# First stage of a fused eight-stage kernel: a reciprocal taken from VectorE to ScalarE's logarithm and exponential, with the next block's scans set before the place where its result is used

## The chip, the cores and the metric

One NeuronCore of a Trainium2 chip runs the whole program in one launch. The metric is the time of one execution on the device in microseconds (us), median of several runs. The engines are called PE (TensorE), ACT (ScalarE), DVE (VectorE), POOL (GpSimd) and SP (the engine that issues DMAs).

## The reference, cut to what matters

The program applies eight residual updates to x of 32 x 64 tokens by 256 channels. The change lies in the first one, a WKV recurrence (k is the normalised x, v is the context):

```
x = x + tanh(g_xattn[0]) * wkv(w, u, layernorm(x), ctx)

step of wkv, with running p, q, o:
    no  = max(o, u + k);  A  = exp(o - no);      E  = exp(u + k - no)
    y   = (A * p + E * v) / (A * q + E)
    no2 = max(w + o, k);  A2 = exp(w + o - no2); E2 = exp(k - no2)
    p, q, o = A2 * p + E2 * v, A2 * q + E2, no2
```

The second update is a mixture of experts (`moe`), the fourth a feed-forward with ternary weights (`ternary`). The others do not enter into this.

## The kernel before, in words

The code is written per engine, by hand: each engine has one list of instructions that it runs in order, and semaphores hold it back. `Chain` (lines 39 to 58) is a helper: `link(ins)` lets the engine wait for its own instruction before it goes on, so that the next one may read what it wrote.

The first stage ("wkv") treats 2048 tokens in 4 blocks of 512. A block lies channel-major, as 128 partitions by 2 x 512 fp32 (1024 per partition). For block b:

- DVE normalises the next block of x (`normalise`: lines 141 to 156), PE turns it (`turn_x`, line 221), ACT copies it out of PSUM as kT (line 248).
- DVE `gaps` (lines 295 to 303): two scans make o (line 299), a small memset (302), and a subtraction makes `gap` (303), which releases `gap_ready`.
- ACT makes the four weights out of `gap` by Relu (256) and Exp (260): first a_new and e_new (the A2 and E2 of the reference), then a_old and e_old (A and E). Each Exp counts up `wkv_exp`.
- DVE multiplies e_new by v (311), runs four scans (313 for p, 315 for q) and makes the denominator a_old * q + e_old (319, 320), in the buffer of `gap`. That releases `den_ready`.
- POOL, on `den_ready`, makes the numerator in three instructions (275, 277, 278) and releases `ev_ready`. DVE makes the reciprocal of the denominator at the same time (322).
- DVE multiplies the two (324, `y_ready`), runs `gaps` of the next block, waits until PE has turned the product back (`turn_y`, line 230), and adds it to x (`residual`, line 173).

The loop of blocks 0 to 2 is a hardware loop, block 3 stands behind it. Beside block 3, ACT prepares the weights of the ternary stage: absolute values (`ternary_abs`, 774), twelve copies of group means out of PSUM (`ternary_means`, 782, in turn with the matmuls of `ternary_sums` on PE, 766), and signs (`ternary_signs`, 790). On PE, `turn_y` of block 3 stands behind `ternary_sums`, which ends with a wait for all twelve copies. The second stage begins with transposes on PE (439) when x is updated, and an ACT copy of them (509).

Of the kernel before, what the change touches and what calls it, by code (L numbers as in the profile page):

```python
# [18 lines left out]
BTOK = BT * P  # L19
# [41 lines left out]
def flamingo_kernel(nc, a, out):  # L61
    ctx = ExitStack()
    with ctx:
# [137 lines left out]
        den_ready = sem("den_ready")  # L201
        y_ready = sem("y_ready")
# [41 lines left out]
        def wkv_scalar(act, link, ph):  # L244
            def block_(b):
                act.wait_ge(wkv_turned, b + 1)
                for c in range(KC):
                    ins = nc.scalar.activation(kT[:, c, :], bank[c][:, :], ACT.Copy)
                ins.then_inc(kT_ready, 1)


                act.wait_ge(gap_ready, b + 1)
                for col, pair in enumerate((((a_new, -1.0), (e_new, 1.0)), ((a_old, -1.0), (e_old, 1.0)))):
                    for buf, sign in pair:
                        for c in range(KC):
# [12 lines left out]
            ternary_means(act)  # L268
            ternary_signs(act)
# [22 lines left out]
        def wkv_vector(dve, link, ph):  # L292
# [12 lines left out]
            def block_(b, last):  # L305
                dve.wait_ge(wkv_turned, b + 1)
                normalise(link, (b + 1) % BLOCKS)
                dve.wait_ge(wkv_exp, 4 * b + 2)
                dve.wait_ge(vT_in, 16 * b + 16)

                link(nc.vector.tensor_tensor(o_sh[:, :, 1:BTOK + 1], e_new, vT, ALU.mult))
                for c in range(KC):
                    nc.vector.tensor_tensor_scan(p_sh[:, c, 1:BTOK + 1], a_new[:, c, :], o_sh[:, c, 1:BTOK + 1],
                                                 0.0, ALU.mult, ALU.add)
                    ins = nc.vector.tensor_tensor_scan(q_sh[:, c, 1:BTOK + 1], a_new[:, c, :], e_new[:, c, :],
                                                       0.0, ALU.mult, ALU.add)
# [12 lines left out]
                residual(0, b, (bank[2], bank[3])).then_inc(x_done, 1)  # L329

            gaps(0)
            with dve.Fori(0, BLOCKS - 1) as b:
                link.enter(b, 6 + LN_LINKS)
                block_(b, False)
# [325 lines left out]
        def conv_scalar(act, link, ph):  # L660
# [14 lines left out]
            for b in range(BLOCKS - 1):  # L675
                results(b)
                fill(b + 1)
                if b == 0:
                    act.wait_ge(gam_ready, 1)
                bit_quantise(link, b)  # L680
# [58 lines left out]
        groups_ready = sem("groups_ready")  # L739
# [12 lines left out]
        def ternary_groups(pool, link):  # L752
# [3 lines left out]
            pool.nop().then_inc(groups_ready, 1)  # L756

        def ternary_sums(pe):


            pe.wait_ge(groups_ready, 1)
# [410 lines left out]
        w2_int = sem("w2_int")  # L1172
        w2_done = sem("w2_done")
# [58 lines left out]
        def attn2_prep_vector(dve, link):  # L1232
# [13 lines left out]
            nc.vector.tensor_scalar(w_int, w_nat, -ROUND, 127.0, ALU.add, ALU.min).then_inc(w2_int, 1)  # L1246
# [14 lines left out]
        def attn2_prep_tensor(pe, ph):  # L1261
            pe.wait_ge(x_done, updated(ph, 0))
            pe.wait_ge(w2_int, 1)
# [8 lines left out]
            ins.then_inc(w2_done, 1)  # L1272

        def attn2_prep_scalar(act):
            act.wait_ge(w2_done, 1)
# [302 lines left out]
        gam_part_ready = sem("gam_part_ready")  # L1578
        gam_done = sem("gam_done")
        gam_ready = sem("gam_ready")  # L1580
# [953 lines left out]
```

## Time and profile before

| | |
|---|---|
| median of 3 runs | 1603.65 us (1602.88 to 1605.0) |
| the profiled execution's own time | 1606.97 us |
| its span in the trace | 1605.2 us |
| PE, DVE, ACT, POOL busy | 79%, 63%, 30%, 20% of the span |
| the wkv stage | from the start to about 127.7 us |
| DVE busy from 41.66 to 69.15 us (one block) | 26.17 of 27.49 us |

The busy shares of the span are averages over eight stages with different limits. The change touches one stage of 8% of the span, so that stage is read from the timeline of its own instructions. The profile names tensors by buffer: all the large ones of this stage are parts of one buffer, `sb_work`, so the line number tells them apart.

### The profile page before, as it was taken

Reading aid. Unit: us, or ns where it says so; the run is one execution under the profiler, and the core shown is the slowest. Engines: PE = TensorE matmul, PEld = TensorE weight load, DVE = VectorE, ACT = ScalarE, POOL = GpSimd, SP = SyncE. Lnnn points to the kernel's source line nnn. Section 1 sums busy time; section 2 is a strip of 40 time slices with the busy share of each in tenths; the row PEclk is TensorE's granted clock in tenths of the full one; section 3 lists DMA queues with packets and bytes.
Section 4 is the critical chain, followed back from the end, with each engine's and each line's share of the span. In section 5 each row is a group of like instructions: output and inputs, shape, how many; then the busy total and the mean of one; then the engine's idle time right before and its main releaser. Section 6 shows DMA issues by size and latency. Waiting matters only on the chain.

```text
span 1605.2 us, 19990 instructions
## 1 busy us (share of the span) xinstructions
PE 1268.8 (79%) x6670; PEld 714.3 (45%) x6670; DVE 1004.4 (63%) x2401; ACT 475.0 (30%) x664; POOL 322.4 (20%) x318
## 2 busy tenths in 40 slices
PE   0127999999979999967777645555898989999997
PEld 0114454545434455645544523222454545456554
DVE  8994453535254346648787799984888888822222
ACT  3462121222103133322332222220454545531110
POOL 2120000000022500014552233334343334000000
PEclk9987999999979999978998766675999999999999
DMA  9100000002000010011011000003232222100001
GB/s 321 32 13 1 0 0 0 0 0 108 1 20 0 0 67 0 0 27 27 2 24 27 0 22 0 0 1 89 87 92 77 88 76 89 41 1 0 0 0 52
DMA packets 67984, 55.75 MB, mean 35 GB/s; under 512 B 24405, under 2 KB 61141, under 8 KB 67669
## 3 DMA queue, kind: packets, MB, share of 16 engines
q1 hardware_dynamic: 67284, 54.73, 11.3%
q8 instruction: 33, 0.54, 0.1%
q10 hardware_dynamic: 640, 0.26, 0.1%
q14 instruction: 27, 0.21, 0.0%
HBM read 39.97 MB, written 14.68 MB: 34 GB/s over the span
## 4 chain that ended last, share of the span: by engine, by line
PE 64%; DVE 19%; issue 11%; ACT 2%; POOL 2%; DMA 1%; DVEq 1%; SPq 0%; POOLq 0%; ACTq 0%
PE banks L1021 7%; PE banks L2034 7%; PE banks L420 6%; PE banks L637 6%; PE banks L416 5%; PE banks L854 3%; PE banks L1028 3%; PE banks L846 3%; PE banks L427 3%; PE banks L431 3%; PE banks L1999 2%; DVE sb_work L1778 2%; PE banks L1346 1%; DVE sb_work L2271 1%; PE banks L1984 1%
## 5 line engine op out<-in xcount | busy, mean ns | idle before, releaser
L2271 DVE TENSOR_REDUCE sb_work<-banks 128x2 f32<-128x512 f32 x256 | 164.7, 685 | 46.1 <-PE banks L1999 43.9
L2143 ACT ACTIVATE sb_work<-banks 128x1024 f32<-128x1024 f32 x128 | 130.9, 1024 | 125.2 <-PE banks L2020 125.1
L537 DVE TENSOR_TENSOR sb_work<-sb_work,banks 128x512 f32<-128x512 f32 x72 | 49.4, 685 | 127.8 <-ACT sb_work L504 127.8
L1459 POOL TENSOR_TENSOR sb_work<-sb_work,sb_consts 128x512 f32<-128x512 f32 x64 | 68.5, 1103 | 248.4 <-ACT sb_work L1403 232.1
L1021 PE MATMUL banks<-sb_work,sb_shelf 128*128 128x512 f32 x256 | 114.9, 594 | 0.0
L420 PE MATMUL banks<-sb_work,sb_shelf 128*128 128x512 f32 (+1 forms) x192 | 93.9, 640 | 8.6 <-DVE sb_work L580 8.6
L504 ACT ACTIVATE sb_work<-banks 128x512 f32<-128x512 f32 x72 | 42.9, 596 | 183.3 <-PE banks L416 116.2
L637 PE MATMUL banks<-sb_work,sb_ctx_nat 128*64 128x512 f32 (+15 forms) x512 | 90.8, 514 | 7.8 <-DVE sb_work L699 7.8
L997 POOL TENSOR_TENSOR sb_late<-sb_w2n 128x1024 f32<-128x1024 f32 x10 | 22.7, 2267 | 366.6 <-DVE sb_work L691 366.0
L1100 DVE TENSOR_TENSOR sb_work<-sb_work,banks 128x512 f32<-128x512 f32 x32 | 22.0, 687 | 113.6 <-ACT sb_work L1086 113.6
L416 PE MATMUL banks<-sb_work,sb_shelf 128*128 128x512 f32 (+1 forms) x192 | 84.9, 593 | 0.0
L2034 PE MATMUL banks<-sb_work,sb_late 128*64 128x256 f32 x512 | 71.5, 401 | 0.3
L1021 PEld LDWEIGHTS banks<-sb_work,sb_shelf 128*128 128x128 f32 x256 | 48.8, 191 | 49.5 <-issue 48.1
L2034 PE MATMUL banks<-sb_work,sb_shelf 128*64 128x256 f32 x512 | 69.7, 393 | 0.1
L1999 PE MATMUL banks<-sb_work 48*128 48x256 bf16 x512 | 58.2, 286 | 13.9 <-DMA sb_work<-scratch 10.9
L854 PE MATMUL banks<-sb_wpr,sb_work 128*128 128x256 f32 x256 | 60.1, 380 | 5.0 <-DVE sb_work L933 5.0
L637 PEld LDWEIGHTS banks<-sb_work,sb_ctx_nat 128*64 128x64 f32 x512 | 36.4, 137 | 61.3 <-issue 45.5
L846 PE MATMUL banks<-sb_work,sb_wgu 128*128 128x512 f16 x256 | 61.5, 387 | 2.5 <-DVE sb_work L915 2.5
L420 PEld LDWEIGHTS banks<-sb_work,sb_shelf 128*128 128x128 f32 (+1 forms) x192 | 34.8, 193 | 64.4 <-issue 44.4
L1086 ACT ACTIVATE sb_work<-banks 128x512 f32<-128x512 f32 x32 | 19.1, 597 | 138.7 <-PE banks L1021 138.7
L1028 PE MATMUL banks<-sb_raw,sb_work 128*128 128x256 f32 x256 | 59.8, 379 | 0.0
L1755 POOL TENSOR_TENSOR sb_work<-sb_work 128x512 f32<-128x512 f32 x32 | 40.6, 1282 | 93.5 <-ACT sb_work L1720 93.3
(284 smaller groups left out, 2478.3 us busy)
## 6 DMA issues: line engine op xcount, KB each, us to landing
sb_work<-scratch SPq DMA_DIRECT2D x64, 192.0 KB
scratch<-sb_work SPq DMA_DIRECT2D x32, 192.0 KB, 2.1
sb_work<-ctx_t SPq DMA_DIRECT2D x16, 256.0 KB, 4.2
scratch<-sb_work SPq DMA_DIRECT2D x32, 128.0 KB, 2.1
sb_work<-ctx_t SPq DMA_DIRECT2D x4, 512.0 KB, 3.6
sb_ctx_nat<-ctx SPq DMA_DIRECT2D x1, 2048.0 KB, 11.0
sb_raw<-wguT SPq DMA_DIRECT2D x1, 2048.0 KB, 15.3
scratch<-sb_work SPq DMA_DIRECT2D x32, 64.0 KB, 1.8
```

The source lines that it names most:

```text
L416: ins = nc.tensor.matmul(dst[0:ms, :], w[:, c, m0:m0 + ms], moe_xT[:, c, :], start=c == 0, stop=c == KC - 1, skip_group_check=True)
L420: ins = nc.tensor.matmul(dst[0:ms, :], w[:, m0:m0 + ms], zz[:, k, :], start=False, stop=True, skip_group_check=True)
L637: ins = nc.tensor.matmul(o, ctx_nat[:, tap, g * SEQ:(g + 1) * SEQ], xg[:, g, :, l0 + 1 + 2 * tap:SEQ + 1 + 2 * tap], start=tap == TILES - ...
L846: ins = nc.tensor.matmul(bank[2 * (m % 2) + half], wgu[:, c, half * FF1 + m * P:half * FF1 + (m + 1) * P], xs[:, c, :], start=c == 0 and n ...
L854: ins = nc.tensor.matmul(bank[4 + t // 2][:, (t % 2) * DIM:(t % 2 + 1) * DIM], h1[:, m % 4, t * P:(t + 1) * P], wpr[:, m, :], start=m == 0 ...
L1021: ins = nc.tensor.matmul(bank[2 * (m % 2) + half], w[:, c, m * P:(m + 1) * P], xT3[:, c, :], start=c == 0, stop=c == KC - 1)
L1028: ins = nc.tensor.matmul(bank[4 + t // 2][:, (t % 2) * DIM:(t % 2 + 1) * DIM], h3[:, m % 4, t * P:(t + 1) * P], w2hT[:, m, :], start=m == ...
L1459: ins = nc.gpsimd.tensor_tensor(km_[:, hf, k, :, :], keys.unsqueeze(1).broadcast_to([P, 8, SEQ]), hm2.unsqueeze(2).broadcast_to([P, 8, SEQ ...
L1999: ins = nc.tensor.matmul(bank[u % 2][:, h * C3:(h + 1) * C3], qS[rows, i, 2 * hp + h, tc * P:(tc + 1) * P], kS[rows, i, 2 * hp + h, :], st ...
L2034: ins = nc.tensor.matmul(bank[6][k * SEQ:(k + 1) * SEQ, u * C3:(u + 1) * C3], vv3[j][:, sc_, 2 * k + u, a_ * VW3:(a_ + 1) * VW3], pt3[:, h ...
L2143: nc.scalar.activation(pt3[:, h % 2, :, :], o, ACT.Exp).then_inc(exp3, 1)
L2271: nc.vector.tensor_reduce(out=mx3[:, tc, k, 2 * hp:2 * hp + 2], in_=bank[u % 2].rearrange("p (h s) -> p h s", h=2), axis=AX, op=ALU.max).t ...
```

## The change

The reciprocal on DVE (line 322) goes. ACT makes it as exp(-ln(den)) in two instructions (`inverse`), and DVE sharpens it with one Newton step: a product and a `scalar_tensor_tensor`; the sign that this leaves is undone in the last product, which becomes a `scalar_tensor_tensor` too. The denominator stays in the buffer of q, so the buffer `gap` is free earlier, and `gaps` of the next block moves from behind the product to in front of the Newton step. ACT makes the old weights first and the new ones second, each pair behind a wait for the reader of the block before (`ev_ready`, `y_ready`); DVE's product e_new * v waits for all four weights in place of the first two. The two q scans now precede the two p scans. Elsewhere semaphores are merged (`groups_ready` into `consts_ready`, `w2_int` and `w2_done` into `w2_step`, `gam_part_ready`, `gam_done` and `gam_ready` into `gam_step`), with the same order of work.

```diff
         def wkv_scalar(act, link, ph):
-            def block_(b):
+            def keys(b):
                 act.wait_ge(wkv_turned, b + 1)
...
+            def inverse(b):
+
+                act.wait_ge(den_ready, b + 1)
+                link(nc.scalar.activation(e_new, q_sh[:, :, 0:BTOK], ACT.Ln))
+                nc.scalar.activation(e_new, e_new, ACT.Exp, scale=-1.0).then_inc(inv_ready, 1)
+
+            def weights(b):
                 act.wait_ge(gap_ready, b + 1)
-                for col, pair in enumerate((((a_new, -1.0), (e_new, 1.0)), ((a_old, -1.0), (e_old, 1.0)))):
+                for col, pair in ((1, ((a_old, -1.0), (e_old, 1.0))), (0, ((a_new, -1.0), (e_new, 1.0)))):
+                    if not isinstance(b, int) or b > 0:
+                        if col == 1:
+                            act.wait_ge(ev_ready, b)
+                        else:
+                            act.wait_ge(y_ready, b)
...
+            keys(0)
+            weights(0)
             with act.Fori(0, BLOCKS - 1) as b:
-                link.enter(b, 2)
-                block_(b)
+                link.enter(b, 3)
+                keys(b + 1)
+                inverse(b)
+                weights(b + 1)
             link.leave(BLOCKS - 1)
             ternary_abs(act)
-            block_(BLOCKS - 1)
+            inverse(BLOCKS - 1)
             ternary_means(act)
             ternary_signs(act)
...
             def block_(b, last):
                 dve.wait_ge(wkv_turned, b + 1)
                 normalise(link, (b + 1) % BLOCKS)
-                dve.wait_ge(wkv_exp, 4 * b + 2)
+                dve.wait_ge(wkv_exp, 4 * b + 4)
                 dve.wait_ge(vT_in, 16 * b + 16)

                 link(nc.vector.tensor_tensor(o_sh[:, :, 1:BTOK + 1], e_new, vT, ALU.mult))
                 for c in range(KC):
-                    nc.vector.tensor_tensor_scan(p_sh[:, c, 1:BTOK + 1], a_new[:, c, :], o_sh[:, c, 1:BTOK + 1],
-                                                 0.0, ALU.mult, ALU.add)
                     ins = nc.vector.tensor_tensor_scan(q_sh[:, c, 1:BTOK + 1], a_new[:, c, :], e_new[:, c, :],
                                                        0.0, ALU.mult, ALU.add)
                 link(ins)
-                dve.wait_ge(wkv_exp, 4 * b + 4)
-                link(nc.vector.tensor_tensor(gap, a_old, q_sh[:, :, 0:BTOK], ALU.mult))
-                nc.vector.tensor_tensor(gap, gap, e_old, ALU.add).then_inc(den_ready, 1)
+                for c in range(KC):
+                    ins = nc.vector.tensor_tensor_scan(p_sh[:, c, 1:BTOK + 1], a_new[:, c, :], o_sh[:, c, 1:BTOK + 1],
+                                                       0.0, ALU.mult, ALU.add)
+                link(ins)
+                link(nc.vector.tensor_tensor(q_sh[:, :, 0:BTOK], a_old, q_sh[:, :, 0:BTOK], ALU.mult))
+                nc.vector.tensor_tensor(q_sh[:, :, 0:BTOK], q_sh[:, :, 0:BTOK], e_old, ALU.add).then_inc(den_ready, 1)
+                if not last:
+                    gaps(b + 1)
+                dve.wait_ge(inv_ready, b + 1)
                 dve.wait_ge(den_ready, b + 1)
-                link(nc.vector.reciprocal(gap, gap))
+
+                link(nc.vector.tensor_tensor(q_sh[:, :, 0:BTOK], q_sh[:, :, 0:BTOK], e_new, ALU.mult))
+                link(nc.vector.scalar_tensor_tensor(out=e_new, in0=q_sh[:, :, 0:BTOK], scalar=2.0, in1=e_new,
+                                                    op0=ALU.subtract, op1=ALU.mult))
                 dve.wait_ge(ev_ready, b + 1)
-                nc.vector.tensor_tensor(ev_old, a_new, gap, ALU.mult).then_inc(y_ready, 1)
-                if not last:
-                    dve.wait_ge(y_ready, b + 1)
-                    gaps(b + 1)
+                nc.vector.scalar_tensor_tensor(out=ev_old, in0=a_new, scalar=-1.0, in1=e_new,
+                                               op0=ALU.mult, op1=ALU.mult).then_inc(y_ready, 1)
+                link(nc.vector.memset(q_sh[:, :, 0:1], 0.0))
                 dve.wait_ge(y_turned, b + 1)
                 residual(0, b, (bank[2], bank[3])).then_inc(x_done, 1)
...
-            pe.wait_ge(groups_ready, 1)
+            pe.wait_ge(consts_ready, 2)
```

The instructions of DVE in the loop, from the second denominator instruction to the sum into x, before (a scan is listed under the name of its instruction form, SCALAR_TENSOR_TENSOR with 512 elements):

```order
L320 TENSOR_TENSOR sb_work<-sb_work 128x1024
L322 RECIPROCAL sb_work<-sb_work 128x1024
L49 REGISTER_ALU
L324 TENSOR_TENSOR sb_work<-sb_work 128x1024
L297 REGISTER_ALU
L299 SCALAR_TENSOR_TENSOR sb_work<-sb_work 128x512 x2
L49 REGISTER_ALU
L302 MEMSET sb_work 128x2x8
L49 REGISTER_ALU
L303 TENSOR_TENSOR sb_work<-sb_work 128x1024
```

and the same stretch in the changed kernel, whose lines are its own (315 to 319 are `gaps`, 343 and 344 the Newton step, 347 the product that releases `y_ready`):

```order
L337 TENSOR_TENSOR sb_work<-sb_work 128x2x512
L313 REGISTER_ALU
L315 SCALAR_TENSOR_TENSOR sb_work<-sb_work 128x512 x2
L49 REGISTER_ALU
L318 MEMSET sb_work 128x2x8
L49 REGISTER_ALU
L319 TENSOR_TENSOR sb_work<-sb_work 128x1024
L343 TENSOR_TENSOR sb_work<-sb_work 128x2x512
L49 REGISTER_ALU
L344 SCALAR_TENSOR_TENSOR sb_work<-sb_work 128x1024
L49 REGISTER_ALU
L347 SCALAR_TENSOR_TENSOR sb_work<-sb_work 128x1024
```

The scans and the subtraction of `gaps` now follow the denominator at once, and two more instructions of 1024 elements stand before the product.

On ACT the loop of the changed kernel holds two table loads in each round, one before the logarithm (255) and one before the exponential (256), and then the weights (268 Relu, 272 Exp) with their new waits:

```order
L255 ACT_TABLE_LOAD
L255 ACTIVATE sb_work<-sb_work 128x1024 [waits den_ready]
L49 ISA
L256 ACT_TABLE_LOAD
L256 ACTIVATE sb_work<-sb_work 128x1024 [waits act_step]
L268 ACTIVATE sb_work<-sb_work,sb_wu 128x512 [waits ev_ready,gap_ready]
L268 ACTIVATE sb_work<-sb_work,sb_wu 128x512
L268 ACTIVATE sb_work<-sb_work,sb_wu_neg 128x512 x2
L49 REGISTER_ALU
L272 ACTIVATE sb_work<-sb_work 128x1024 [waits act_step]
L272 ACTIVATE sb_work<-sb_work 128x1024
L268 ACTIVATE sb_work<-sb_work,sb_wu_neg 128x512 [waits y_ready]
```

Before, this loop held no table load and the weights waited for `gap_ready` alone.

On ACT behind the loop, the order before (the last weights of block 3, the means, the signs):

```order
L260 ACTIVATE sb_work<-sb_work 128x1024 [waits act_step]
L260 ACTIVATE sb_work<-sb_work 128x1024
L782 ACTIVATE sb_late<-banks 128x512 [waits mean_done] x12
L790 ACTIVATE sb_wgu<-sb_raw 128x2048 x2
L790 ACTIVATE sb_wpr<-sb_raw 128x2048
```

and in the changed kernel (795 are the absolute values, 803 the means, 811 the signs):

```order
L795 ACTIVATE sb_late<-sb_raw 128x2048 x2
L255 ACT_TABLE_LOAD
L255 ACTIVATE sb_work<-sb_work 128x1024 [waits den_ready]
L256 ACT_TABLE_LOAD
L256 ACTIVATE sb_work<-sb_work 128x1024 [waits act_step]
L803 ACTIVATE sb_late<-banks 128x512 [waits mean_done] x12
L811 ACTIVATE sb_wgu<-sb_raw 128x2048 x2
L811 ACTIVATE sb_wpr<-sb_raw 128x2048
```

The means and signs now stand behind a wait for the denominator of block 3.

## Rows read from the trace of the kernel before

**Rows 1.** Busy time by engine in one stretch: start:end, us; PE, PEld, DVE, ACT, POOL busy us
```profile
41.66:69.15 27.49, 3.93 (x16) 3.14 (x16) 26.17 (x41) 10.10 (x14) 6.51 (x3) 1.00 0.06 20
```
**Rows 2.** Timeline, DVE, block 1: start us, us, engine, line, operation, tiles, count
```profile
57.12 1.20 DVE L315 TENSOR_TENSOR_SCAN sb_work<-sb_work 128x512 f32<-128x512 f32 x1
58.45 1.23 DVE L319 TENSOR_TENSOR sb_work<-sb_work 128x1024 f32<-128x1024 f32 x1
...
60.97 6.55 DVE L322 RECIPROCAL sb_work<-sb_work 128x1024 f32<-128x1024 f32 x1
67.87 1.23 DVE L324 TENSOR_TENSOR sb_work<-sb_work 128x1024 f32<-128x1024 f32 x1 [0.35 <-POOL sb_work L278]
69.22 2.34 DVE L299 TENSOR_TENSOR_SCAN sb_work<-sb_work 128x512 f32<-128x512 f32 x2
71.74 1.23 DVE L303 TENSOR_TENSOR sb_work<-sb_work 128x1024 f32<-128x1024 f32 x1
72.89 1.40 DVE L173 SCALAR_TENSOR_TENSOR sb_x<-banks,sb_gates,sb_x 128x512 f32 x2
...
80.01 1.21 DVE L311 TENSOR_TENSOR sb_work<-sb_work 128x1024 f32<-128x1024 f32 x1
```
**Rows 3.** Timeline, POOL, the numerator of block 1
```profile
61.02 2.17 POOL L275 TENSOR_TENSOR sb_work<-sb_work 128x1024 f32<-128x1024 f32 x1 [20.74 <-DVE sb_work L320]
63.35 2.00 POOL L277 TENSOR_TENSOR sb_work<-sb_work 128x1024 f32<-128x1024 f32 x1 [0.16 <-POOL sb_work L275]
65.42 2.34 POOL L278 TENSOR_TENSOR sb_work<-sb_work 128x1024 f32<-128x1024 f32 x1
```
**Rows 4.** Timeline, DVE and POOL in the third attention stage, where both are at work
```profile
728.03 1.61 DVE L1486 TENSOR_TENSOR sb_work<-sb_work 128x1024 f32<-128x1024 f32 x1
...
744.09 1.22 DVE L1486 TENSOR_TENSOR sb_work<-sb_work 128x1024 f32<-128x1024 f32 x1
...
724.52 4.04 POOL L1459 TENSOR_TENSOR sb_work<-sb_work,sb_consts 128x512 f32<-128x512 f32 x4 [3.64 <-PE banks L1316]
728.52 3.35 POOL L1466 TENSOR_TENSOR sb_x<-sb_x,sb_shelf 128x1024 f32 x1
```
**Rows 5.** Lines 1760 and 1485 by themselves: count, duration in ns least/median/most
```profile
L1760 POOL TENSOR_TENSOR sb_x<-sb_x,sb_late x4: 2342/2355/2359, 936.2 to 1050.6; 128x1024 f32 x4
...
L1485 DVE TENSOR_REDUCE sb_work<-sb_work x16: 1220/1220/1221, 726.8 to 902.2; 128x16 f32<-128x1024 f32 x16
```
**Rows 6.** Timeline, DVE and ACT, the first block
```profile
25.00 1.22 DVE L311 TENSOR_TENSOR sb_work<-sb_work 128x1024 f32<-128x1024 f32 x1
...
26.20 2.00 ACT L260 ACTIVATE sb_work<-sb_work 128x1024 f32<-128x1024 f32 x2
```
**Rows 7.** Timeline, ACT, first and last group of the weights of block 2
```profile
73.00 1.33 ACT L256 ACTIVATE sb_work<-sb_work,sb_wu_neg 128x512 f32<-128x512 f32 x2 [17.20 <-DVE sb_work L303]
...
80.08 2.01 ACT L260 ACTIVATE sb_work<-sb_work 128x1024 f32<-128x1024 f32 x2
```
**Rows 8.** Timeline, ACT, a table load in the last stage and what follows it
```profile
1429.62 1.28 ACT L1086 ACT_TABLE_LOAD   x1
1431.37 0.60 ACT L1086 ACTIVATE sb_work<-banks 128x512 f32<-128x512 f32 x1 [0.46 <-PE banks L1021]
```
**Rows 9.** Timeline, DVE and ACT, the end of block 3 and the start of the next stage
```profile
115.88 6.55 DVE L322 RECIPROCAL sb_work<-sb_work 128x1024 f32<-128x1024 f32 x1
...
122.80 1.23 DVE L324 TENSOR_TENSOR sb_work<-sb_work 128x1024 f32<-128x1024 f32 x1 [0.36 <-POOL sb_work L278]
126.15 1.41 DVE L173 SCALAR_TENSOR_TENSOR sb_x<-banks,sb_gates,sb_x 128x512 f32<-128x512 f32 x2 [2.13 <-PE banks L230]
...
109.48 5.95 ACT L782 ACTIVATE sb_late<-banks 128x512 bf16<-128x512 f32 x12
...
120.83 1.28 ACT L509 ACT_TABLE_LOAD   x1
129.64 1.08 ACT L509 ACTIVATE sb_work<-banks 128x512 f32<-128x512 f32 x2 [7.52 <-PE banks L439]
```

More of the change, by code:

```diff
@@ L201, in flamingo_kernel @@
         den_ready = sem("den_ready")
+        inv_ready = sem("inv_ready")
         y_ready = sem("y_ready")
@@ L332, in wkv_vector @@
             with dve.Fori(0, BLOCKS - 1) as b:
-                link.enter(b, 6 + LN_LINKS)
+                link.enter(b, 9 + LN_LINKS)
                 block_(b, False)
@@ L678, in conv_scalar @@
                 if b == 0:
-                    act.wait_ge(gam_ready, 1)
+                    act.wait_ge(gam_step, 5)
                 bit_quantise(link, b)
@@ L755, in ternary_groups @@
                 link(nc.gpsimd.memset(groups[k * QG:(k + 1) * QG, k * QG:(k + 1) * QG], 1.0))
[L756 removed]
+            pool.nop().then_inc(consts_ready, 1)
         def ternary_sums(pe):
[L761 removed]
+            pe.wait_ge(consts_ready, 2)
             pe.wait_ge(abs_ready, 1)
@@ L1171, in flamingo_kernel @@
         a2_in = sem("a2_in")
-        w2_int = sem("w2_int")
-        w2_done = sem("w2_done")
+        w2_step = sem("w2_step")
         a2_w_ready = sem("a2_w_ready")
@@ L1245, in attn2_prep_vector @@
             link(ins)
-            nc.vector.tensor_scalar(w_int, w_nat, -ROUND, 127.0, ALU.add, ALU.min).then_inc(w2_int, 1)
+            nc.vector.tensor_scalar(w_int, w_nat, -ROUND, 127.0, ALU.add, ALU.min).then_inc(w2_step, 1)
             for par in range(2):
@@ L1262, in attn2_prep_tensor @@
             pe.wait_ge(x_done, updated(ph, 0))
-            pe.wait_ge(w2_int, 1)
+            pe.wait_ge(w2_step, 1)
             for k in range(2):
@@ L1271, in attn2_prep_tensor @@
                                            start=True, stop=True)
-            ins.then_inc(w2_done, 1)
+            ins.then_inc(w2_step, 1)
         def attn2_prep_scalar(act):
-            act.wait_ge(w2_done, 1)
+            act.wait_ge(w2_step, 2)
             for k, (dst, scl) in enumerate(((wqT2, sq_b), (woT2, so_b))):
@@ L1577, in flamingo_kernel @@
         bit_b_in = sem("bit_b_in")
-        gam_part_ready = sem("gam_part_ready")
-        gam_done = sem("gam_done")
-        gam_ready = sem("gam_ready")
+        gam_step = sem("gam_step")
         bit_w_ready = sem("bit_w_ready")
@@ L1595, in bit_sums @@
             nc.vector.tensor_reduce(out=gam_part[:, k:k + 1], in_=raw[:, k * 2048:(k + 1) * 2048], axis=AX,
-                                    op=ALU.add, apply_absolute_value=True).then_inc(gam_part_ready, 1)
+                                    op=ALU.add, apply_absolute_value=True).then_inc(gam_step, 1)
         def bit_prep_vector(dve, link):
-            dve.wait_ge(gam_done, 1)
+            dve.wait_ge(gam_step, 4)
             link(nc.vector.tensor_scalar(gam, bank[0][:, 0:3], 1.0 / (FF2 * DIM), 1e-5, ALU.mult, ALU.max))
-            nc.vector.reciprocal(gamr, gam).then_inc(gam_ready, 1)
+            nc.vector.reciprocal(gamr, gam).then_inc(gam_step, 1)
         def bit_prep_tensor(pe):
-            pe.wait_ge(gam_part_ready, 3)
-            nc.tensor.matmul(bank[0][:, 0:3], ones[:, :], gam_part[:, :], start=True, stop=True).then_inc(gam_done, 1)
-            pe.wait_ge(gam_ready, 1)
+            pe.wait_ge(gam_step, 3)
+            nc.tensor.matmul(bank[0][:, 0:3], ones[:, :], gam_part[:, :], start=True, stop=True).then_inc(gam_step, 1)
+            pe.wait_ge(gam_step, 5)
         bit_dsts = (gwT[:, 0, :, :], gwT[:, 1, :, :], owT)
```

1 line of the change is left out of this document (removed).

## The prediction

> **What bounds the stage now.** The busy time by stretch comes first: in one block of the first stage DVE is busy 26.17 of 27.49 us [rows 1], and ACT, POOL and PE have room. So a block is DVE's own list in a row. The timeline of DVE then shows the one long instruction, the reciprocal: 6.55 us from 60.97, after which DVE still waits 0.35 us for POOL [rows 2]. POOL's numerator starts at 61.02 and ends at 67.76 (65.42 + 2.34) [rows 3]. This is the point on which all turns: **the reciprocal lies beside the numerator**, and the product of both (67.87) waits for the numerator. A reciprocal of no length at all would gain nothing by itself. What can be gained is DVE's freedom in those 6.9 us, for `gaps`, which now runs from 69.22 to 72.97, behind the product. PE turns the product meanwhile, and the sum into x starts at 72.89.
>
> **Is DVE free there?** The third view is a stage where DVE and POOL work side by side. DVE's product of two SBUF tensors, line 1486, takes 1.22 us alone (744.09). At 728.03 it takes 1.61: POOL's instruction of that moment ends at 728.56 (724.52 + 4.04), and 1.22 us before DVE's end at 729.64 is 728.42, so DVE did nothing until POOL was nearly done [rows 4]. The next POOL instruction, line 1466, started at 728.52 and took 3.35 us where the same form takes 2.355 elsewhere [rows 4, 5]: it stood still until 729.52, the end of DVE's product. The two take turns, a whole instruction at a time, and each turn starts some 0.13 us before the other's end. Instructions of DVE with one input don't show it: line 1485 takes 1.22 us all 16 times, POOL at work or not [rows 5]. The reciprocal has one input. What the change puts in its place has two throughout: two scans, the subtraction, two Newton instructions.
>
> **The block in the new order.** Zero is the time at which the reciprocal started (60.97).
> - Demand on the shared turn: two scans (2.34 together), the subtraction 1.23, the two Newton instructions at 1.23 each (1024 elements with two inputs, like line 319) [rows 2] and POOL's 2.17, 2.00 and 2.34 [rows 3].
> - In turns, first come first served: scan to 1.1; POOL to 3.2; second scan to 4.2; POOL to 6.1; subtraction to 7.2; POOL to 9.4; the Newton pair 9.3 to 11.8; the last product 11.8 to 13.0. If DVE keeps its turn for instructions that follow without a wait, POOL ends at 11.7 instead, and the product again at 13.0. Both orders give 13.0.
> - Before, the product ended at 69.10, which is 8.1, and the sum into x started at 11.9 [rows 2]. Now nothing is left to lie beside PE's turning. That wait was open in block 3: 124.03 to 126.15, 2.1 us [rows 9]. The sum starts at 15.1: **3.2 later**.
> - The scans are split by one more wait of DVE on itself. After the last scan (58.32) the next instruction started 0.13 later, where the two scans of 69.22 overlap by 0.06 (2.34 for 2 x 1.20) [rows 2]. I take 0.2 for each block.
> - The weights of ACT cost nothing. A block's weights take 9.1 us (73.00 to 82.09) [rows 7]. The new wait on `ev_ready` starts them at 9.4 to 11.7, the wait on `y_ready` (13.0) holds only the second pair, which is due at 14.0 or 16.2, so they end at 18.5 to 20.8. DVE asks for them at 15.1 + 7.1 = 22.2 (72.89 to 80.01 is the way from the sum to line 311) [rows 2]. Cover: 1.4 us at least. Behind these waits on ACT's queue stand only the keys and logarithm of the next block, due later. The load of v still goes out on `y_ready`, with 9.2 us to land where it had 10.9.
> - Logarithm, table load and exponential: 1.0 + 1.28 + 1.0 (each half of the 2.00 in rows 6, the load of rows 8), from 0.1 to 3.5 us. The Newton pair is not reached before 5.3 in either order: nothing. The load in front of the logarithm has no wait before it and runs early.
>
> A block then costs 3.4 more. Three blocks (from denominator to denominator): **10.1**.
>
> **The first block.** DVE's product needs four weights in place of two. It ran at 25.00; the last Exp ended at 28.20 [rows 6]. With the split scans: **+3.4**. No block lies ahead to hide it.
>
> **The end of the stage.** Block 3 has no `gaps`. The Newton pair waits for the exponential (3.5); POOL's second instruction holds the turn to 4.4; Newton product to 5.5, POOL to 7.7, second Newton instruction to 8.8, last product to 10.1. ACT's twelve means (5.95 us [rows 9]) no longer run before the denominator but after the exponential, 3.5 to 9.4, and PE's turning of y stands behind them: 10.1 holds. Turning and sum as before end at 13.6, PE's next transposes at 15.6. But ACT has the signs still to do, which ended 5.4 us after the means (115.43 to 120.83), then a table load of 1.28: free at 16.2 to 16.4. Line 509 started at 13.76 (129.64 - 115.88) [rows 9]: **+2.6**. In the rows ACT had idled 7.52 us there; that cover is gone.
>
> The merged semaphores cost nothing: same order, and POOL's `groups` are written in the first microseconds.
>
> **Sum:** 10.1 + 3.4 + 2.6 = 16.1. The profiled execution had 1606.97 us, so 1623.1 there; against the median of 1603.65, **1620**. Later stages move by the same amount.
>
> One price on which a page speaks otherwise: the row of a table load shows 1.28 us, and the next activation started 0.46 us later, for which PE is named [rows 8], so at most 0.46 more. The Trainium skill ("ScalarE: Activation LUTs", "What ACT_TABLE_LOAD costs") adds a drain of about 1.38 to every switch. By that the exponential ends at 4.9, hidden in the loop; block 3's means and signs move by 1.3, and the sum would be 17.4.
>
> **Bounds.** No row shows a scan or a `scalar_tensor_tensor` with two SBUF inputs beside POOL. Between a scan that waits like line 1486 and one that is left alone like line 1485, I take the first, since it reads two tensors. The other end is rival 1. Upwards: if the turns don't overlap at their ends (0.13 us, six times in a block of the loop), 0.8 more in each of three blocks and 0.5 in the last, 19; with twice that for turns that change hands slowly, 22.
>
> **Rivals.**
> 1. *Only the form that the rows show takes turns* (the subtraction and the Newton product), scans and `scalar_tensor_tensor` not. Then the scans run under POOL's first instruction, the subtraction to 3.6, POOL to 5.5, Newton product to 6.6, POOL to 8.8, last product at 10.1. The sum starts at 12.2, +0.3; with the split +0.5, three times 1.5; plus 3.4 and 2.6: +7.5, **1611**. For it: no row of the other forms. Against: what sets 1486 apart from 1485 is the second tensor, not the form. The Trainium skill ("SBUF — State Buffer", "Who interferes with whom") says that a DVE instruction with two SBUF inputs contends with a GpSimd instruction that reads SBUF. By that rule all five take turns, and the sum is the 16.1 above.
> 2. *No turns in this stage: not slower.* `gaps` and the Newton pair fit under POOL's 6.9 us, the product ends at 8.1 as before, the sum starts at 10.2, 1.7 earlier, less 0.2 for the split: -4.5 in three blocks. The first block's 3.4 and the end's 2.6 remain: +1.5, **1605**, within 0.2%. It decides for this if the scans under POOL still take 1.2 us. For it: POOL's three instructions and DVE's five would fit side by side. Against: line 1486 [rows 4].
> 3. *The change gains what its few words promise*: as 2, with the first block's 3.4 and the end's 2.6 hidden after all: 1603.65 less 4.5, **1599**. Nothing in the rows names a cover for either.
>
> **Numbers.** 0.2% (3.2 us) is about what a measurement of this kernel can tell from no change. The forecast 0.75 (its own range 1616 to 1625), rival 1 0.14, rival 2 0.07, rival 3 0.03, something dearer 0.01. Slower by over 0.2%: forecast, rival 1 and the dearer case, 0.90; the same 0.07; faster 0.03. The range that leaves out no more than 2 in 10 goes down over rival 1's point and up to the bound of turns without overlap: 1610 to 1626.
>
> **What would show it.** In the profile after: the scans of `gaps` and the subtraction (315, 319) with 2 to 3 us where they have 1.2; POOL's numerator instructions stretched, its end 9.4 or 11.7 us after the denominator; the last product (347) ending near 13.0; blocks 30.9 us apart instead of 27.5; the first product of block 0 at 28.2; ACT at line 531 16.4 us after the last denominator, with no idle time before it. Wrong, if the scans stay at 1.2 (rival 2), if only 319 and 343 are stretched (rival 1), or if DVE waits for `wkv_exp` in a block past the first.

## The result, and the profile after

The changed kernel took **1621.38 us** (median of 4 runs, 1619.1 to 1623.67) against 1603.36 (4 runs, 1602.88 to 1605.0): a ratio of **1.0111**, 95% interval 1.0093 to 1.0128. The forecast was 1620, slower. The profiled execution took 1623.67 us with a span of 1621.8.

**The stage.** Busy time by engine in two stretches of the changed kernel: first from the end of block 0's denominator to that of block 1's, then from the end of block 3's to the start of the second stage's copy (line 531, which was 509). Columns as in [rows 1].

```profile
36.83:67.56 30.73, 3.94 (x16) 3.14 (x16) 27.63 (x44) 14.78 (x18) 8.92 (x3) 1.00 0.21 65
...
129.02:145.03 16.01, 7.18 (x24) 3.46 (x24) 9.70 (x15) 15.92 (x19) 7.39 (x3) 0.84 0.00 0
```

A block is 30.73 us where it was 27.49 [rows 1]. POOL has the same three instructions, and is busy 8.92 us with them instead of 6.51. In the last stretch ACT is busy 15.92 of 16.01 us, so it looks like the bound there; x2_num_dve below tests that.

**DVE, block 0.** Timeline: start us, us, engine, line, operation, tiles, count; in brackets the idle time before it.

```profile
28.32 1.23 DVE L327 TENSOR_TENSOR sb_work<-sb_work 128x1024 f32<-128x1024 f32 x1 [3.25 <-ACT sb_work L272]
...
35.60 1.23 DVE L337 TENSOR_TENSOR sb_work<-sb_work 128x1024 f32<-128x1024 f32 x1
36.74 4.26 DVE L315 TENSOR_TENSOR_SCAN sb_work<-sb_work 128x512 f32<-128x512 f32 x2
41.09 0.07 DVE L318 MEMSET sb_work<- 128x16 f32 x1
41.19 2.69 DVE L319 TENSOR_TENSOR sb_work<-sb_work 128x1024 f32<-128x1024 f32 x1
43.80 3.36 DVE L343 TENSOR_TENSOR sb_work<-sb_work 128x1024 f32<-128x1024 f32 x1
47.19 1.23 DVE L344 SCALAR_TENSOR_TENSOR sb_work<-sb_work 128x1024 f32<-128x1024 f32 x1
48.45 1.23 DVE L347 SCALAR_TENSOR_TENSOR sb_work<-sb_work 128x1024 f32<-128x1024 f32 x1
...
51.95 1.41 DVE L173 SCALAR_TENSOR_TENSOR sb_x<-banks,sb_gates,sb_x 128x512 f32 x2 [2.26 <-PE banks L231]
```

The first row answers to [rows 6]: 28.32 instead of 25.00. Then the stretched ones: the two scans take 4.26 together (2.34 in [rows 2]; the second one alone, from 37.88, 3.13), the subtraction 2.69 (1.23), the first Newton instruction 3.36. The memset between them, which reads no tensor, takes its 0.07 us in the middle of a POOL instruction. The second scan by itself:

```profile
37.88 3.13 DVE L315 TENSOR_TENSOR_SCAN sb_work<-sb_work 128x512 f32<-128x512 f32 x1
```

**POOL's numerator**, block 0 and block 3 (start us, us; answers to [rows 3]):

```profile
36.91 3.01 POOL L291 TENSOR_TENSOR sb_work<-sb_work 128x1024 f32<-128x1024 f32 x1 [33.95 <-DVE sb_work L337]
40.09 2.71 POOL L293 TENSOR_TENSOR sb_work<-sb_work 128x1024 f32<-128x1024 f32 x1 [0.17 <-POOL sb_work L291]
42.88 3.20 POOL L294 TENSOR_TENSOR sb_work<-sb_work 128x1024 f32<-128x1024 f32 x1
...
129.10 2.18 POOL L291 TENSOR_TENSOR sb_work<-sb_work 128x1024 f32<-128x1024 f32 x1 [21.56 <-DVE sb_work L337]
131.44 2.00 POOL L293 TENSOR_TENSOR sb_work<-sb_work 128x1024 f32<-128x1024 f32 x1 [0.17 <-POOL sb_work L291]
133.52 3.21 POOL L294 TENSOR_TENSOR sb_work<-sb_work 128x1024 f32<-128x1024 f32 x1
```

In block 0 each is 0.7 to 0.9 us longer than before, about what was left of the DVE instruction that ran as it began. In block 3, where DVE waits for ACT's exponential until 132.51, the first two have their old 2.17 and 2.00.

**DVE, block 3**, behind that wait:

```profile
132.51 2.01 DVE L343 TENSOR_TENSOR sb_work<-sb_work 128x1024 f32<-128x1024 f32 x1 [3.49 <-ACT sb_work L256]
134.56 3.25 DVE L344 SCALAR_TENSOR_TENSOR sb_work<-sb_work 128x1024 f32<-128x1024 f32 x1
137.85 1.23 DVE L347 SCALAR_TENSOR_TENSOR sb_work<-sb_work 128x1024 f32<-128x1024 f32 x1
```

Line 344 takes 1.23 us in block 0, where POOL was through, and 3.25 here, beside POOL's last. So the `SCALAR_TENSOR_TENSOR` form takes turns too.

**ACT**, block 0 and the end of the stage:

```profile
36.86 1.06 ACT L255 ACTIVATE sb_work<-sb_work 128x1024 f32<-128x1024 f32 x1 [6.39 <-DVE sb_work L337]
37.94 1.28 ACT L256 ACT_TABLE_LOAD   x1
39.23 1.06 ACT L256 ACTIVATE sb_work<-sb_work 128x1024 f32<-128x1024 f32 x1
...
131.42 1.06 ACT L256 ACTIVATE sb_work<-sb_work 128x1024 f32<-128x1024 f32 x1
132.38 5.96 ACT L803 ACTIVATE sb_late<-banks 128x512 bf16<-128x512 f32 x12
138.11 3.81 ACT L811 ACTIVATE sb_wgu<-sb_raw 128x2048 bf16<-128x2048 f32 x2
141.72 2.01 ACT L811 ACTIVATE sb_wpr<-sb_raw 128x2048 f32<-128x2048 f32 x1
143.74 1.28 ACT L531 ACT_TABLE_LOAD   x1
145.03 1.08 ACT L531 ACTIVATE sb_work<-banks 128x512 f32<-128x512 f32 x2
```

The inverse is ready at 40.3, and DVE's first Newton instruction starts at 43.80: hidden in the loop. At the end, exponential, means, signs and table load follow one another without a gap. The second stage starts at 145.03, where it was 129.64 [rows 9]: **+15.4** of the 16.6 that the span grew.

### The profile page after: what moved, and what is told of

It is laid out like the page before. It is cut to its first block, busy times and chain, and to the rows that moved or that the text cites. A ratio compares the mean times of both kernels' runs of the same rounds, so it can differ in the third digit from the quotient of the medians.

```text
span 1621.8 us, 20036 instructions
## 1 busy us (share of the span) xinstructions
PE 1269.3 (78%) x6670; PEld 713.5 (44%) x6670; DVE 1007.4 (62%) x2409; ACT 494.1 (30%) x680; POOL 330.9 (20%) x318
## 4 chain that ended last, share of the span: by engine, by line
PE 63%; DVE 24%; issue 6%; ACT 4%; DMA 1%; DVEq 1%; POOL 0%; SPq 0%; ACTq 0%; POOLq 0%
PE banks L1042 7%; PE banks L2052 7%; PE banks L442 6%; PE banks L659 6%; PE banks L438 5%; PE banks L875 3%; PE banks L1049 3%; PE banks L867 3%; PE banks L449 3%; PE banks L453 3%; PE banks L2017 2%; DVE sb_work L1796 2%; PE banks L1366 1%; DVE sb_work L2289 1%; DVE sb_st L141 1%
## 5 line engine op out<-in xcount | busy, mean ns | idle before, releaser
L2161 ACT ACTIVATE sb_work<-banks 128x1024 f32<-128x1024 f32 x128 | 130.9, 1024 | 127.1 <-PE banks L2038 126.8
```

Source lines behind the costliest of these rows:

```text
L2161: nc.scalar.activation(pt3[:, h % 2, :, :], o, ACT.Exp).then_inc(exp3, 1)
```

## The experiments

Theory 1 is that of the forecast: DVE's instructions with two inputs in SBUF and POOL's numerator take turns. Theory 2: the stretch comes from ACT, whose logarithm, table load and exponential run in the same microseconds. All edits are to the changed kernel; where a diff is shown against another run, the text names that run. "Second stage" is the start of the copy that is line 531 there; "block" is from denominator to denominator, blocks 0 to 1, 1 to 2 and 2 to 3.

| kernel | median us | ratio to before, 95% | block us | second stage us |
|---|---|---|---|---|
| before | 1603.4 | 1 | 27.5, 27.5, 27.4 | 129.64 |
| changed | 1621.4 | 1.0111 [1.0093, 1.0128] | 30.7, 30.7, 30.7 | 145.03 |
| x1_recip_ahead | 1619.0 | 1.0098 [1.0076, 1.0119] | 32.7, 32.7, 32.6 | 145.57 |
| x2_num_dve | 1614.8 | 1.0071 [1.0052, 1.0090] | 28.7, 28.7, 28.7 | 139.02 |
| x3_new_first | 1619.6 | 1.0095 [1.0075, 1.0115] | 30.8, 30.8, 30.7 | 141.95 |
| x4_gaps_back | 1615.6 | 1.0067 [1.0043, 1.0090] | 29.5, 29.5, 29.5 | 138.39 |
| x5_pool_halves | 1623.7 | 1.0114 [1.0090, 1.0138] | 30.9, 30.9, 30.9 | 145.51 |
| x8_dve_newton | 1602.3 | 0.9988 [0.9976, 1.0000] | 26.7, 27.7, 27.7 | 128.73 |
| x6_dve_only | 1591.9 | 0.9916 [0.9898, 0.9934] | 24.2, 25.2, 25.2 | 118.65 |
| x7_ratio | 1585.2 | 0.9871 [0.9850, 0.9891] | 21.7, 22.0, 25.3 | 110.60 |
| x9_means_early | 1580.5 | 0.9851 [0.9834, 0.9868] | 21.7, 22.0, 21.6 | 106.88 |

The ratios of x1 to x4 go by runs of before with a median of 1603.38, the later ones by 1605.3; x5_pool_halves has two runs, the others four to ten. Against before, the shift of the median is 2.4 us below to 3.9 us above the shift of the second stage's start; where in the later stages that arises was not traced. The second stage's start, read from one trace of each kernel, is the sharper measure.

**x1_recip_ahead: the old reciprocal behind the moved gaps.**

```diff
                 if not last:
                     gaps(b + 1)
-                dve.wait_ge(inv_ready, b + 1)
                 dve.wait_ge(den_ready, b + 1)
-                link(nc.vector.tensor_tensor(q_sh[:, :, 0:BTOK], q_sh[:, :, 0:BTOK], e_new, ALU.mult))
...
+                link(nc.vector.reciprocal(q_sh[:, :, 0:BTOK], q_sh[:, :, 0:BTOK]))
```

> The changed kernel with the old reciprocal put back on DVE, the next block's gaps left in front of it, and the new weights made first again. Theory 1 (DVE's instructions with two SBUF inputs and POOL's numerator take turns): the two scans under the numerator still take 1.2 and 3.1 us and the subtraction 2.7, the reciprocal starts only 7.3 us after the denominator and takes its 6.55, the last product ends at 15.1 (12.85 in the changed kernel), a block takes 32.9 us (30.73), first block -3.3, end of the stage -2.3: about 1622. Theory 2 (the stretch comes from ACT's logarithm, table load and exponential, which are gone here): scans and subtraction at 1.2, gaps done after 3.8, product ends at 11.6, a block 29.5: about 1612.

DVE and POOL, block 0 (the denominator ends at 33.57):

```profile
33.49 4.26 DVE L306 TENSOR_TENSOR_SCAN sb_work<-sb_work 128x512 f32<-128x512 f32 x2
...
37.94 2.69 DVE L310 TENSOR_TENSOR sb_work<-sb_work 128x1024 f32<-128x1024 f32 x1
40.55 6.54 DVE L333 RECIPROCAL sb_work<-sb_work 128x1024 f32<-128x1024 f32 x1
47.12 1.23 DVE L335 TENSOR_TENSOR sb_work<-sb_work 128x1024 f32<-128x1024 f32 x1
...
39.62 3.21 POOL L285 TENSOR_TENSOR sb_work<-sb_work 128x1024 f32<-128x1024 f32 x1
```

ACT does nothing here in that time, and scans and subtraction take 4.26 and 2.69 as in the changed kernel to the hundredth. Theory 2 is out. The reciprocal runs beside POOL's last instruction (to 42.83) at its full speed, 6.54 us. The product ends 14.8 us after the denominator (15.1 expected), a block is 32.7 (32.9), the second stage starts at 145.57, as expected within 0.5. The median, 1619.0 for 1622, is off by no more than the spread named above. So with the old reciprocal kept, the moved gaps cost 5.2 us in each block (under 0.1 of it from the scans' new order, which x1_recip_ahead keeps too): the reciprocal lay beside POOL's work for nothing, and the gaps that took its place there do not.

**x2_num_dve: the numerator on DVE, POOL idle.**

```diff
                     gaps(b + 1)
+                nc.vector.tensor_tensor(a_new, a_old, p_sh[:, :, 0:BTOK], ALU.mult)
+                link(nc.vector.tensor_tensor(ev_old, e_old, vT, ALU.mult))
+                nc.vector.tensor_tensor(a_new, a_new, ev_old, ALU.add).then_inc(ev_ready, 1)
                 dve.wait_ge(inv_ready, b + 1)
```

> The changed kernel with the numerator's three instructions on DVE, behind the gaps, POOL idle in the stage. Theory 1: no instruction of DVE is stretched; gaps 3.8 us, numerator 3 x 1.23, Newton pair 2.5, product ends 11.2 us after the denominator (12.85), a block takes 29.1 us (30.73); the end of the stage is ACT's and does not move: 1621.4 - 5 = about 1616, so DVE doing all the work itself beats DVE and POOL together. Theory 2 (ACT causes the stretch): scans still at 2 to 3 us, the numerator's 3.7 come on top: about 1624.

DVE, block 0:

```profile
36.75 2.33 DVE L305 TENSOR_TENSOR_SCAN sb_work<-sb_work 128x512 f32<-128x512 f32 x2
...
39.27 1.23 DVE L309 TENSOR_TENSOR sb_work<-sb_work 128x1024 f32<-128x1024 f32 x1
40.41 1.22 DVE L330 TENSOR_TENSOR sb_work<-sb_work 128x1024 f32<-128x1024 f32 x1
...
43.94 1.22 DVE L336 TENSOR_TENSOR sb_work<-sb_work 128x1024 f32<-128x1024 f32 x1
```

ACT runs its inverse here and nothing is stretched: theory 1 again. The numerator takes DVE 3.5 us (40.41 to 43.94), and a block falls to 28.7 us (29.1 expected). In this order of work one engine doing all of it beats two: POOL needs 6.5 us for the same three instructions, and beside them DVE's own took 5.5 us longer (4.26, 2.69 and 3.36 us for 2.33, 1.23 and 1.22). It does not beat the kernel before, where the reciprocal lies beside POOL (27.5). The end of the stage tests a second step of the forecast. The last product of block 3 now ends 7.2 us after the denominator instead of 10.1, and the second stage still starts 16.0 us after it (139.02 - 123.01), as in the changed kernel: ACT's means, signs and table load bind there, not DVE.

**x3_new_first and x4_gaps_back: the change taken apart.**

```diff
-                for col, pair in ((1, ((a_old, -1.0), (e_old, 1.0))), (0, ((a_new, -1.0), (e_new, 1.0)))):
+                for col, pair in ((0, ((a_new, -1.0), (e_new, 1.0))), (1, ((a_old, -1.0), (e_old, 1.0)))):
...
-                dve.wait_ge(wkv_exp, 4 * b + 4)
+                dve.wait_ge(wkv_exp, 4 * b + 2)
...
                 link(ins)
+                dve.wait_ge(wkv_exp, 4 * b + 4)
                 link(nc.vector.tensor_tensor(q_sh[:, :, 0:BTOK], a_old, q_sh[:, :, 0:BTOK], ALU.mult))
```

> The changed kernel with the new weights made first again, and the first product waiting for two weights instead of four. Theory: only the first block gains, its first product starts at 25.0 instead of 28.3 us; blocks stay 30.7 us apart: 1621.4 - 3.3 = about 1618. Rival: the order also matters in the loop (DVE would be seen waiting for weights, or the weights' start would move the period): a period other than 30.7, and a time other than 1618 by three times that difference.

The first product starts at 25.01 instead of 28.32, blocks stay at 30.8, the second stage starts at 141.95, 3.1 earlier. As expected; the median, 1619.6 for 1618, is within the spread. x4_gaps_back adds this:

```diff
-                if not last:
-                    gaps(b + 1)
                 dve.wait_ge(inv_ready, b + 1)
...
                 link(nc.vector.memset(q_sh[:, :, 0:1], 0.0))
+                if not last:
+                    gaps(b + 1)
                 dve.wait_ge(y_turned, b + 1)
```

> As x3_new_first, and the next block's gaps moved back behind the last product: the change of the reciprocal alone. Theory 1: scans and subtraction at 1.2 us; the Newton pair and POOL's numerator still take turns as in the last block of the changed kernel (product ends 10.1 us after the denominator), then 3.8 us of gaps: the sum into x starts at 13.9 (15.1), a block takes 29.5 us: 1618 - 3.6 = about 1614.5, faster than x3_new_first. Rival (moving the gaps ahead is what gains, and the inverse on ACT is what costs): slower than x3_new_first, 1621 or more, as the gaps' 3.8 us lie on the path again.

DVE, block 0 (the denominator ends at 33.57):

```profile
37.06 2.00 DVE L342 TENSOR_TENSOR sb_work<-sb_work 128x1024 f32<-128x1024 f32 x1 [3.49 <-ACT sb_work L256]
39.10 3.25 DVE L343 SCALAR_TENSOR_TENSOR sb_work<-sb_work 128x1024 f32<-128x1024 f32 x1
42.39 1.23 DVE L346 SCALAR_TENSOR_TENSOR sb_work<-sb_work 128x1024 f32<-128x1024 f32 x1
...
43.76 2.34 DVE L315 TENSOR_TENSOR_SCAN sb_work<-sb_work 128x512 f32<-128x512 f32 x2
...
47.43 1.40 DVE L173 SCALAR_TENSOR_TENSOR sb_x<-banks,sb_gates,sb_x 128x512 f32 x2
```

The scans are back at 2.34, the Newton pair is stretched. The sum starts 13.9 us after the denominator, as expected. At the second stage's start the 15.4 us of the whole change divide into three steps: the new reciprocal +8.8 (138.39 - 129.64; x4_gaps_back also keeps the scans' order and the weights' waits), the gaps moved ahead of it +3.6 (141.95 - 138.39), the old weights first +3.1. Of the 8.8, some 6.1 come from the three blocks and 2.5 from the end, where ACT's inverse now stands before its means and signs. **Taken in this order, each of the three parts loses.** The steps add up because each run is the one before it with one part more, so their sum proves nothing; and what a part costs hangs on the others: beside the old reciprocal the moved gaps cost 5.2 us a block, beside the new one 1.3 (30.8 for 29.5).

**x5_pool_halves: what the unit of a turn is.**

```diff
-                link(nc.gpsimd.tensor_tensor(a_new, a_old, p_sh[:, :, 0:BTOK], ALU.mult))
+                for c in range(KC):
+                    ins = nc.gpsimd.tensor_tensor(a_new[:, c, :], a_old[:, c, :], p_sh[:, c, 0:BTOK], ALU.mult)
+                link(ins)
```

and so for the other two instructions.

> The changed kernel with POOL's three numerator instructions cut into two halves each (128x512). Theory 1, turns by whole instructions, first come first served: each of DVE's instructions waits for one half only, so scan 2, subtraction and both Newton instructions take 2.1 to 2.3 us each (3.1, 2.7, 3.4 and 1.2 in the changed kernel); POOL's last half ends at about 11.3 instead of 9.25, the last product at 12.6 (12.85): the block and the time hardly change, 30.5 and 1621. Rival (the two share a rate, each running slower while the other runs, whatever the size of the pieces): durations stay at 3.1, 2.7, 3.4, 1.2, POOL's end at 9.3.

DVE, block 0:

```profile
40.28 1.78 DVE L325 TENSOR_TENSOR sb_work<-sb_work 128x1024 f32<-128x1024 f32 x1
41.99 2.11 DVE L349 TENSOR_TENSOR sb_work<-sb_work 128x1024 f32<-128x1024 f32 x1
44.13 2.00 DVE L350 SCALAR_TENSOR_TENSOR sb_work<-sb_work 128x1024 f32<-128x1024 f32 x1
48.58 1.23 DVE L353 SCALAR_TENSOR_TENSOR sb_work<-sb_work 128x1024 f32<-128x1024 f32 x1 [2.45 <-POOL sb_work L299]
```

2.69, 3.36 and 1.23 became 1.78, 2.11 and 2.00 (2.1 to 2.3 were expected): each waits for half a POOL instruction at most. POOL's last half ends 11.6 us after the denominator (11.3 expected, 9.3 by the rival). The two do not share a rate; they hand over between instructions. The last product ends 13.0 us after the denominator (12.6 expected, 12.85 in the changed kernel). Smaller pieces buy nothing: DVE's Newton pair is through earlier, at 46.13 instead of 48.42, and then the product waits 2.45 us for POOL.

**x8_dve_newton and x6_dve_only: a better order.** Both have POOL idle in the stage, the new weights first, and this order of DVE: q scans, denominator, p scans and numerator (ACT's inverse beside them), product, then the gaps beside PE's turning of y. ACT's absolute values and means are set into earlier blocks, for which its loop and PE's are written out. DVE's part of x6_dve_only (x8_dve_newton has the Newton step between the wait and the product):

```diff
+                link(nc.vector.tensor_tensor(gap, a_old, q_sh[:, :, 0:BTOK], ALU.mult))
+                nc.vector.tensor_tensor(gap, gap, e_old, ALU.add).then_inc(den_ready, 1)
                 for c in range(KC):
                     ins = nc.vector.tensor_tensor_scan(p_sh[:, c, 1:BTOK + 1], a_new[:, c, :], o_sh[:, c, 1:BTOK + 1],
                                                        0.0, ALU.mult, ALU.add)
                 link(ins)
+                link(nc.vector.tensor_tensor(a_new, a_old, p_sh[:, :, 0:BTOK], ALU.mult))
+                link(nc.vector.tensor_tensor(ev_old, e_old, vT, ALU.mult))
+                link(nc.vector.tensor_tensor(a_new, a_new, ev_old, ALU.add))
+                dve.wait_ge(inv_ready, b + 1)
+                nc.vector.tensor_tensor(ev_old, a_new, e_new, ALU.mult).then_inc(y_ready, 1)
                 if not last:
                     gaps(b + 1)
```

> The changed kernel's inverse and Newton step kept, but POOL idle (numerator on DVE), the logarithm started before the p scans, gaps behind the last product (beside PE's turning of y), new weights first, and the MLP weights' absolute values and means done on ACT in earlier blocks. No turns are left, the inverse is hidden, ACT free at the end. DVE's list alone sets the block: 26.9 us; line 531's counterpart starts at 127.4 us (129.6 before, 145.0 in the changed kernel): about 1601. So the Newton step's 2.5 us would leave nearly nothing of the gain. Rival: the later stages take part of the 16 us that the changed kernel lost, then the time is not 1601 although the stage ends at 127.

> As x8_dve_newton, without the Newton step (the exponential of minus the logarithm is used as it is). DVE's block 24.4 us, the first stage's last product 7.4 us after the denominator, line 531's counterpart at 117.4 us (129.6 before): about 1591, faster than the kernel before. Rival (the inverse is not hidden or ACT binds the end): DVE seen waiting for the inverse, or ACT without idle time before that line; then above 1595.

With the Newton step 1602.3, level with the kernel before (the interval ends at 1.0000); without it 1591.9, faster by 0.8%. The step costs the 2.5 us a block that its two instructions take (26.7 and 24.2). Both miss by 1.3 us at the second stage (128.73 for 127.4, 118.65 for 117.4), and the rival of x6_dve_only has a part in it. In both kernels the inverse is not hidden in blocks 1 and 2, where DVE waits 1.1 to 1.2 us for it, as ACT comes to the logarithm late, behind the absolute values and the means that were set there:

```profile
62.47 1.23 DVE L333 TENSOR_TENSOR sb_work<-sb_work 128x1024 f32<-128x1024 f32 x1 [1.06 <-ACT sb_work L256]
```

Many moves are made at once here. In this order of work only the Newton step was tried by itself; how the rest of the gain divides is not shown.

**x7_ratio: one old weight instead of two.** The old weights enter only as a quotient, so r = exp(gap - u) can stand for both. This form overflows where gap - u exceeds what an fp32 exponential can hold, which the kernel before cannot. Against x6_dve_only:

```diff
+                for c in range(KC):
+                    nc.scalar.activation(a_old[:, c, :], gap[:, c, :], ACT.Exp,
+                                         bias=wu_neg[:, 1, c:c + 1]).then_inc(wkv_exp, 1)
...
-                link(nc.scalar.activation(e_new, gap, ACT.Ln))
+                link(nc.scalar.activation(e_new, gap, ACT.Ln, bias=ones[:, 0:1]))
```

> As x6_dve_only, with both old weights replaced by their ratio r, one exponential of gap minus u: the product is (r p + v) / (r q + 1), with the 1 as the logarithm's bias. Numerator and denominator lose one DVE instruction each, ACT loses four activations: block 21.95 us, line 531's counterpart at 107.6 us (129.6 before): about 1581. Rival: weights or inverse are no longer covered (DVE waits for wkv_exp or for the inverse): up to 3 us more in each block, 1590.

Two blocks came as expected, the third at 25.3 us: 1585.2 where 1581 was expected, between theory and rival. The timelines name the cause. PE's sums for the means stood behind its turning of the last block's x, ACT behind the sums, the inverse behind ACT, and DVE waited for that:

```profile
71.33 5.99 ACT L791 ACTIVATE sb_late<-banks 128x512 bf16<-128x512 f32 x12 [3.75 <-PE banks L775]
...
82.25 1.23 DVE L335 TENSOR_TENSOR sb_work<-sb_work 128x1024 f32<-128x1024 f32 x1 [3.78 <-ACT sb_work L256]
```

**x9_means_early: that wait taken away.** Against x7_ratio:

```diff
             for b in range(BLOCKS - 1):
+                if b == BLOCKS - 2:
+                    ternary_sums(pe)
                 pe.wait_ge(xn_ready, BLOCKS * ph + b + 2)
                 pe.wait_ge(kT_ready, b + 1)
                 turn_x(b + 1)
-                if b == BLOCKS - 2:
-                    ternary_sums(pe)
                 turn_y(b)
```

> x7_ratio with PE's sums for the means in front of its turning of the last block's x instead of behind it. In x7_ratio ACT stood idle 3.75 us before the means, waiting for PE, whose sums stood behind a wait for DVE; the inverse of the third block came 3.4 us late and DVE waited 3.78 us for it. Theory: that wait goes, the third block takes 21.9 us as the second, line 531's counterpart starts at 107.2 us instead of 110.6: about 1582. Rival: the means end too late for the inverse all the same (ACT's weights, means and inverse fill the block): DVE still waits over 2 us, the time stays at 1585.

The third block takes 21.6 us (21.9 expected), the second stage starts at 106.88 (107.2), and the time is **1580.5 us, 1.5% below the kernel before**, the fastest version found. It has no Newton step, and it can overflow as x7_ratio can.

## Why the prediction was right

- **The reciprocal lies beside the numerator; its removal gains nothing.** Held, as far as it was tried. x4_gaps_back replaces it with the inverse and the Newton step and leaves the gaps where they were: the product ends 10.1 us after the denominator (43.62 - 33.57) instead of 8.1, and the stage is 8.8 us longer. A block with no reciprocal and nothing in its place was not run.
- **All two-input forms take turns with POOL.** This was the open step, as no row of before showed a scan or a `SCALAR_TENSOR_TENSOR` beside POOL. Both are stretched, so rival 1 falls; rivals 2 and 3 fall with the scans. The Trainium skill ("SBUF — State Buffer", "Who interferes with whom") states the rule for two SBUF inputs in general, and the trace agrees: 3.13 us for the second scan of block 0, 3.25 for line 344 in block 3, against 6.54 to 6.55 for the reciprocal with its one input, whether POOL works beside it nearly throughout (before) or for 2.3 us (x1_recip_ahead). The prediction's other half, that instructions with one input don't show it, was read too widely from line 1485: a small one-input instruction is held back in the trace of before (line 148, in the last section). In this stage it cost the forecast nothing, as no such instruction lies beside the numerator.
- **First come, first served.** Held turn by turn. After the denominator (36.83) POOL's instructions end at 3.1, 6.0 and 9.25 us (forecast 3.2, 6.1, 9.4), the last product at 12.85 (13.0), the sum starts at 15.1 (15.1). The other order that was named, with POOL's end at 11.7, did not come.
- **3.4 us for each block.** It was 3.23 (30.73 - 27.50): three blocks 9.7, not 10.1. The mis-sized term is the split of the scans: 0.2 was taken, but from the start of the first product to the end of the denominator the way grew by 0.07 us only, from 8.44 to 8.51.
- **The first block, +3.4.** The denominator ends at 36.83 instead of 33.44: 3.4. Two small misses cancel: the first product starts 3.32 us later, not 3.2, and the split costs 0.07, not 0.2.
- **The weights cost nothing.** DVE never waits for them past block 0: line 327 follows line 156 without idle time in blocks 1 to 3. In block 1 they are ready at 55.25 and asked for at 59.07.
- **The end, +2.6.** It was 2.2: 16.0 us after the denominator instead of 13.8. The forecast's range for ACT, 16.2 to 16.4, was a little high, and it took the upper end. That ACT binds there is shown by x2_num_dve.
- **The sum.** 9.7 + 3.4 + 2.2 = 15.3, the trace shows 15.4, the forecast had 16.1. The span grew by 16.6 and the medians differ by 18.0 (interval 14.9 to 20.5). "Later stages move by the same amount" did not hold: 1.2 us of the span and 2.6 of the medians lie behind the stage and were not traced to an instruction. Across this study's kernels the two shifts differ by up to 3.9 us (x3_new_first: +16.2 and +12.3). So the sum was 0.7 too high, the later stages added more than that, and that 1620 lies within 1.4 us of the result is in part luck; the three terms of the stage, each within 0.4 us of what was measured, are not.
- **The table load.** The Trainium skill ("ScalarE: Activation LUTs", "What ACT_TABLE_LOAD costs") adds a drain of about 1.38 us to every switch to another set. The trace disagrees: the load starts 0.02 us after the logarithm (36.86 + 1.06), and the exponential 0.01 us after the load (37.94 + 1.28). The forecast's 1.28 was right, and the 0.46 more that it allowed did not come.

## What to carry to other kernels

Before you shorten an instruction, look at what runs beside it: the costly reciprocal lay beside POOL's work for nothing, and what replaced it could not. Where two engines hand over instruction by instruction, count their demands as one list; giving all of it to the faster engine can beat the split (28.7 against 30.7 us a block), and cutting the pieces smaller did not help here. Work that leaves one engine arrives on another: ask what stands behind it there, at the end of the loop above all, where ACT had 7.5 us of idle time before and was the bound after.

## What the runs showed of the hardware that was not expected

- The price of a turn does not scale with the waiting instruction. Additions of 128x4 on DVE, 0.16 us by themselves, take 0.94 and 1.01 us in the third attention stage of the changed kernel, where POOL runs a row of instructions of 1.02 us each (3.06 for three):

```profile
753.47 0.94 DVE L145 TENSOR_TENSOR sb_mv<-sb_st 128x4 f32<-128x4 f32 x1
754.33 0.15 DVE L146 TENSOR_TENSOR sb_mv<-sb_st 128x4 f32<-128x4 f32 x1
754.40 1.01 DVE L147 TENSOR_TENSOR sb_ve<-sb_st 128x4 f32<-128x4 f32 x1
...
752.34 3.06 POOL L1479 TENSOR_TENSOR sb_work<-sb_work,sb_consts 128x512 f32<-128x512 f32 x3
```

  In the first stage none of these small ones lies beside POOL, so the forecast lost nothing by leaving them out.
- Two inputs are not the whole rule. In the same stage of the kernel before, a `tensor_scalar` of 128x4 with one tensor as input (line 148) takes 0.97 us beside one POOL instruction, and 0.17 elsewhere:

```profile
739.95 0.97 DVE L148 TENSOR_SCALAR sb_mv<-sb_mv 128x4 f32<-128x4 f32 x1
...
739.86 1.04 POOL L1459 TENSOR_TENSOR sb_work<-sb_work,sb_consts 128x512 f32<-128x512 f32 x1
```

  What sets it apart from the reciprocal and from line 1485 [rows 5], which have one input too and are not held back, was not tried.
- A memset of DVE (line 318, 0.07 us at 41.09) ends in the middle of a POOL instruction (40.09 to 42.80): this one, which reads no tensor, is not held back. Whether a POOL instruction that only writes would hold DVE back was not tried.
